# A token mixer stack: initial value of a scan without a copy, and a slot loop written out

## Chip, cores and metric

One core of one Trainium2 chip. The metric is device time in microseconds of one execution of the program. Kernels are written per engine: TensorE (PE in the profile, its weight loads PEld), VectorE (DVE), ScalarE (ACT), GpSimd (POOL) and the sync engine (SP), each with an instruction stream of its own, ordered against the others by semaphores that the kernel's author places by hand.

## What is computed

The input x has shape (4, 2048, 256): 4 streams, 2048 tokens, 256 features. Four residual layers follow each other.

```
x = x + attn_a(layernorm(x))       # linear recurrence over tokens, per head, then RMS norm and o_w
x = x + ffn(layernorm(x))          # W, plus the one of four low-rank branches that a router picks
x = x + attn_b(layernorm(x))       # attention over the 4 streams, per token and head
x = x + ffn(layernorm(x))
```

The first layer is the recurrence S = lam * S + k v^T, o = q S. As q and k do not depend on the token, it comes down to y[t] = lam * y[t-1] + x[t] for each feature and stream, with a constant gain behind it. It is this y that has to be carried from one block of tokens to the next.

## The kernel before, in words

The 2048 tokens are cut into NB = 16 blocks of 128. A block goes through five stages (numbers 4, 3, 2, 1, 0 in the code, the oldest block in stage 0). A **slot** t holds stage k of block t + k - 1 for every k, interleaved by hand: each engine has a function `slot` that lists its pieces in order, with `if on[k]` before each. Slots run from -3 to 16; slots 1 to 12 hold all five stages. All data stay in SBUF and PSUM but for one load and one store of 512 KB in each slot, issued by SP.

`run_slots` (L292) drives each engine: slots -3 to 1 are written out; slots 2 to 11 are a loop of five passes of two slots (two, as buffers alternate), `eng.Fori` at L298; slots 12 to 16 are written out again. Inside the loop the numbers that semaphores are compared with (L263 `waiter`) come from registers that are made at the start of a pass (L299), outside they are constants. In the loop `ends` (L278), which adds a wait for the previous user of a PSUM bank, returns at once. At the end of a pass each of the five engines jumps back on its own, so there are four jumps back.

The scan: in stage 4 TensorE transposes the normalised rows XN into the PSUM tile tp (L403), and VectorE runs eight `tensor_tensor_scan` instructions (L1243, 4 streams x 2 halves of the features, 128 tokens each) from tp into Y. Each takes its initial value from one column of the small tile carry. Then VectorE waits for the scans, and copies the last column of Y to carry (L1247); this copy raises the semaphore `scanned`. TensorE waits for `scanned` before it writes tp again: in `o_transposes(1, 3)` (L462), which turns products of the attention in PV, and in the transposes of stage 2 (L403 again, with `ln_T[2]`); ScalarE waits for it before it squares Y (L698), and TensorE before it projects Y (L418).

TensorE's order in this part of a slot, as the source has it at L493 to L529: qkv_group(15), up(0), qkv_group(14), transposes of stage 3 (L403), out_project(0), qkv_group(10), out_project(1) (L470), o_transposes(1, 3) (L462), out_project(2), transposes of stage 2 (L403), which also wait for OT_LO of the transposes before (`oT_kept[1]`, VectorE L1304, itself behind ScalarE's OT_HI at L721). VectorE's order behind the scan: QK products 1 and 2 of the second half (L1320), then OT_LO (L1304). GpSimd at that time runs the products PV of the attention's first half (L962, L970) and then waits for XLT, to form XD (L991).

Of the kernel before, what the change touches and what calls it, by code (L numbers as in the profile page):

```python
# [1 line left out]

# [2 lines left out]

F32 = mybir.dt.float32
# [31 lines left out]
def token_mixer_stack(nc, x, out, ident, same_head, log_decay, qk, norm_w, o_wT, w_qkvT, w_v, w_outT,  # L38
# [6 lines left out]
    with ctx:  # L45
# [32 lines left out]
        W_UP = sb("W_UP", [3 * UP, D], F16)  # L78
        identity16 = sb("identity16", [P, P], F16)
        m_half = sb("m_half", [P, S])  # L80
        carry = sb("carry", [P, ND, S])


        X = [sb(f"X{b}", [P, S, D]) for b in range(2)]
# [175 lines left out]
        NSTAGE = 5  # L260
        FIRST_SLOT, LAST_SLOT = -3, NB

        def waiter(eng, t, at):  # L263

            def wait(s, k, nth=None):
                if t is not None and t + k <= 0:
                    return
                if nth is None:
                    value = at[k] if t is None else min(t + k, NB)
                elif t is None:  # L270
                    value = at[k] * NSTEP - (NSTEP - 1 - nth)
                else:
                    value = (min(t + k, NB) - 1) * NSTEP + nth + 1
                eng.wait_ge(s, value)

            def ends(users, place):  # L278
                if t is None:
                    return  # L280
                for back in range(1, len(users) * (NSTAGE + 1)):
                    turn, u = divmod(place - back, len(users))
                    s, k, *nth = users[u]
                    if 0 <= t + k + turn - 1 < NB:
                        wait(s, k + turn, *nth)
                        return
            return wait, ends

        def stages(t):
            return [t is None or 0 <= t + k - 1 < NB for k in range(NSTAGE)]  # L290

        def run_slots(eng, slot, spread, prepare=None):  # L292
            first, end = 2, NB - 4
            if prepare:
                prepare()
            for t in range(FIRST_SLOT, first):
                slot(t, None, t % 2, t)
            with eng.Fori(first, end - 1, 2) as i:  # L298
                at = {k: eng.snap(i + k) for k in range(spread[0], spread[1] + 2)}  # L299
                slot(None, at, first % 2, i)  # L300
                slot(None, {k: at[k + 1] for k in range(spread[0], spread[1] + 1)}, (first + 1) % 2, i + 1)
            for t in range(end, LAST_SLOT + 1):
                slot(t, None, t % 2, t)

        block = ctx.enter_context(nc.Block())

# [1 line left out]
        @block.sync  # L308
        def _(sp):
            head_loads = [(qk_in[:, :, :], qk), (head_ones, same_head), (decay[:, :], log_decay),  # L310
                          (nw[:, :], norm_w), (identity[:, :], ident), (WO_A[:, :, :], o_wT)]
            out_loads = [(stage_v, w_v), (stage_out[0], w_outT[:, 0:6, :]), (stage_out[1], w_outT[:, 6:NF, :])]
            ffn_loads = [(SIM[:, :], sim), (TEMP[:, :], temp.broadcast_to([PROJ, 1])), (WP[:, :], w_p),
                         (BP[:, :], b_p), (BROW[:, 0:PROJ], b_row.broadcast_to([P, PROJ])),
                         (W_FFN[:, :, 0:D + PROJ + NR], w_ffnT), (LNWB[:, :, :], ln_wb)] + [
                             (up_stage[UP * i:UP * i + NR, :], w_up) for i in range(3)]
            assert (len(head_loads), len(out_loads), len(ffn_loads)) == N_LOADS

            def load(b, par):
                sp.dma_start(X[par][:, :, :], x[:, bass.ds(b * P, P), :].rearrange("s t f -> t s f")  # L320
                             ).then_inc(x_loaded[par], 16)

            def store(b):
                sp.dma_start(out[:, bass.ds(b * P, P), :].rearrange("s t f -> t s f"),
                             X3[:, :, :]).then_inc(stored, 16)
# [8 lines left out]
            def slot(t, at, par, n):  # L334
                wait, ends = waiter(sp, t, at)
                on = stages(t)
                if on[4]:
                    if t is None or t > -3:
                        wait(res_scaled, 2)
                        load(n + 3, (par + 3) % 2)  # L340
                if on[0]:
                    wait(ffn_added[1], 0)
                    store(n - 1)

            run_slots(sp, slot, (0, 2))
            sp.wait_ge(stored, 16 * NB)

        @block.tensor
        def _(pe):
# [140 lines left out]
            def slot(t, at, par, n):  # L490
                wait, ends = waiter(pe, t, at)
                on = stages(t)
                if on[1]:  # L493
                    wait(qkv_kept[9], 1)
# [148 lines left out]
                    wait(oT_kept[1], 1, 2)  # L643
                    gate_T(0)

            run_slots(pe, slot, (0, 3), gains)

        @block.scalar
        def _(act):
# [106 lines left out]
            def slot(t, at, par, n):  # L756
                wait, ends = waiter(act, t, at)
                on = stages(t)

                def x_of(k):  # L760
# [123 lines left out]
                    wait(hgT_done[1], 0)  # L884
                    keep_gT(1)

            run_slots(act, slot, (-1, 3), decay_exponential)

        @block.gpsimd
        def _(pool):  # L890
# [112 lines left out]
            def slot(t, at, par, n):  # L1003
                wait, ends = waiter(pool, t, at)
                on = stages(t)
                if on[2]:
                    settle()
# [112 lines left out]
                    router_logits(0)  # L1120
                restart()

            run_slots(pool, slot, (0, 4))

        @block.vector
        def _(dve):
# [17 lines left out]
            def head_weights():  # L1144

                mark(dve.memset(ones[:, :], 1.0))
                mark(dve.memset(carry[:, :, :], 0.0))
                dve.wait_ge(head_loaded, 16 * N_LOADS[0])
                dve.tensor_tensor(qk_prod[:, :], qk_in[:, 0, :], qk_in[:, 1, :], ALU.mult
                                  ).then_inc(qk_multiplied, 1)  # L1150

                dve.wait_ge(decay_exp, 1)
                link(dve.tensor_scalar(decay[:, :], decay[:, :], 1.0, None, ALU.add))
                link(dve.reciprocal(decay[:, :], decay[:, :]))
                dve.wait_ge(gain_summed, 1)
# [78 lines left out]
            def head_statistics(k, xa, par, n):  # L1234

                dve.wait_ge(x_loaded[par], n * 8 + 8 * (k + 1 - par))
# [12 lines left out]
            def mean_square():  # L1249
                dve.tensor_scalar(MS[:, :], ssq_ps, 1.0 / D, RMS_EPS, ALU.mult, ALU.add  # L1250
# [40 lines left out]
            def add_attn_b(wait, at, r, n, t):  # L1291

                if t is None or t + at > 1:
                    dve.wait_ge(stored, n * 16 + 16 * (at - 1))
# [53 lines left out]
            def slot(t, at, par, n):  # L1348
                wait, ends = waiter(dve, t, at)
                on = stages(t)  # L1350
                summed.clear()

# [12 lines left out]
                    wait(lg_ready[1], 0)  # L1365
                    maximum(1)
                if on[4]:
                    head_statistics(4, x_of(4), (par + 3) % 2, n)
                if on[1]:
                    wait(oT_high[0], 1, 1)  # L1370
                    low_oT(0, 1)
# [81 lines left out]
                if on[1]:  # L1453
                    wait(out_done, 1, 3)
                    wait(res_ready, 1)
                    add_attn_b(wait, 1, R[par], n, t)
                if on[2]:
                    wait(qkv_done[13], 2)
                    product(1, 0)
# [17 lines left out]
                    keep_rest(1)  # L1477
                restart()

            run_slots(dve, slot, (0, 4), head_weights)  # L1480


_IN = ["x", "ident", "same_head", "log_decay", "qk", "norm_w", "o_wT", "w_qkvT", "w_v", "w_outT", "ln_wb",
# [50 lines left out]
```

## Time and profile before

| | us |
|---|---|
| three runs, median (lowest to highest) | 1147.93 (1147.83 to 1148.51) |
| the profiled execution | 1149.12 |
| its span, first to last instruction | 1147.3 |
| mean granted TensorE clock in it | 0.957 of full speed |

How the rows below are read. A row of the page's first part gives busy time, its share of the span, and instructions. A row of the view by stretches gives a stretch, its length, then busy time and number of instructions of PE, PEld, DVE, ACT and POOL, the granted clock, the share of the DMA engines' time and GB/s. A row of waits gives who waited for whom: us in total, times, the longest. A row of durations gives them in ns as least/median/most. A row of a timeline gives start, duration, engine, line, operation, output<-inputs, shapes, count, and in brackets the idle time before it with its releaser. A row of the chain gives start, duration and what. "issue" is time in which an engine waited for nothing that the profile shows. The stretches in the rows of group 2 begin at the first of the eight scans of a slot, so each is one slot long.

### The profile page before, as it was taken

To read this page: it belongs to the slowest core of one execution; us is meant where nothing else is said; L and a number is where in the kernel's file an instruction comes from. 1 tells how busy PE (TensorE), PEld (TensorE's weight loads), DVE (VectorE), ACT (ScalarE), POOL (GpSimd) and SP (SyncE) were. 2 spreads that over 40 slices of the span, in tenths; PEclk is the share of its full clock that TensorE was granted. 3 is DMA by queue.
4 is the path that set the end of the run, shared out by engine and by line. 5 is a ranking of instruction groups with operands and counts; after the bars stand their busy time and mean duration, and the time that the engine had idled before them with its cause. 6 is when DMAs were issued, how large, how long until landed. Compare 5 with 4: busy or idle time off the path is not lost.

```text
span 1147.3 us, 19850 instructions
## 1 busy us (share of the span) xinstructions
PE 1017.4 (89%) x7274; PEld 729.0 (64%) x7274; DVE 913.0 (80%) x1666; ACT 580.5 (51%) x1417; POOL 866.2 (75%) x970
## 2 busy tenths in 40 slices
PE   2458799999998999989998999989999999989873
PEld 2344467676766777666766677666776767666662
DVE  3347989898988888978987888978989898877721
ACT  1345455546474746546473745547464746553312
POOL 1224788889797888879796888879798888896661
PEclk9669899999999999999999999999999999989987
DMA  7000000001000000001000000001000000000000
GB/s 250 1 0 19 19 1 19 20 1 38 1 19 21 19 19 19 19 2 37 1 19 21 19 19 19 19 2 32 7 19 20 20 19 1 20 1 20 1 19 19
DMA packets 20062, 24.13 MB, mean 21 GB/s; under 512 B 1693, under 2 KB 18698, under 8 KB 19850
## 3 DMA queue, kind: packets, MB, share of 16 engines
q1 hardware_dynamic: 19978, 22.91, 6.0%
q8 instruction: 65, 1.06, 0.4%
q14 instruction: 19, 0.16, 0.0%
HBM read 14.52 MB, written 8.39 MB: 20 GB/s over the span
## 4 chain that ended last, share of the span: by engine, by line
PE 70%; DVE 18%; issue 6%; ACT 3%; POOL 2%; DMA 0%; SPq 0%; POOLq 0%; DVEq 0%; ACTq 0%
PE qkv_ps L394 32%; PE tp L462 9%; PE acc L446 7%; PE acc L470 6%; PE acc L418 5%; DVE QK L1320 5%; DVE Y L1243 4%; PE tp L403 4%; PE tp L428 3%; DVE BS L1216 2%; DVE X L1288 2%; PE acc L454 1%; PE acc L477 1%; PE tp L410 1%; PE tp L381 1%
## 5 line engine op out<-in xcount | busy, mean ns | idle before, releaser
L962 POOL TENSOR_TENSOR PV<-V,PR 128x1536 f32<-128x1536 f32 x128 | 352.7, 2761 | 42.0 <-DVE PR L1344 41.6
L1320 DVE TENSOR_TENSOR QK<-K,qkv_ps 128x1536 f32<-128x1536 f32 x128 | 219.7, 1745 | 35.3 <-PE qkv_ps L394 30.8
L1327 DVE TENSOR_REDUCE SC<-QK 128x24 f32<-128x1536 f32 x128 | 221.0, 1738 | 0.0
L970 POOL TENSOR_TENSOR PV<-PV 128x512 f32<-128x512 f32 x128 | 162.3, 1273 | 4.7
L462 PE MATMUL tp<-identity,PV 128*128 128x128 f32 x1024 | 134.4, 277 | 22.4 <-DVE carry L1247 18.8
L394 PE MATMUL qkv_ps<-W_HI,DHI 128*128 128x512 f16 x384 | 147.0, 383 | 2.4 <-DVE QK L1320 1.2
L394 PE MATMUL qkv_ps<-W_LO,DHI 128*128 128x512 f16 x384 | 147.1, 383 | 0.0
L394 PE MATMUL qkv_ps<-W_HI,DLO 128*128 128x512 f16 x384 | 147.0, 383 | 0.0
L462 PEld LDWEIGHTS tp<-identity,PV 128*128 128x128 f32 x1024 | 119.0, 143 | 42.7 <-issue 22.5
L470 PE MATMUL acc<-W_OUT_HI,OT_HI 128*128 128x256 f16 x512 | 139.6, 273 | 0.1
L470 PE MATMUL acc<-W_OUT_LO,OT_HI 128*128 128x256 f16 x512 | 139.6, 273 | 0.0
L470 PE MATMUL acc<-W_OUT_HI,OT_LO 128*128 128x256 f16 x512 | 139.6, 273 | 0.0
L721 ACT ACTIVATE OT_HI<-tp 128x512 f16<-128x512 f32 x128 | 75.7, 591 | 75.8 <-PE tp L462 75.7
L394 PE MATMUL qkv_ps<-W_HI,XH 128*128 128x512 f16 x256 | 99.5, 389 | 13.5 <-issue 12.2
L691 ACT ACTIVATE K<-qkv_ps 128x512 f32<-128x512 f32 x96 | 57.1, 595 | 96.8 <-PE qkv_ps L394 96.8
L1304 DVE TENSOR_TENSOR OT_LO<-tp,OT_HI 128x512 f16<-128x512 f32 x128 | 86.1, 682 | 22.5 <-ACT OT_HI L721 22.5
L394 PE MATMUL qkv_ps<-W_LO,XH 128*128 128x512 f16 x256 | 99.5, 389 | 0.0
L394 PE MATMUL qkv_ps<-W_HI,XL 128*128 128x512 f16 x256 | 99.5, 389 | 0.0
L403 PE MATMUL tp<-identity,XN 128*128 128x128 f32 x384 | 53.9, 287 | 36.5 <-ACT XN L684 25.5
L677 ACT ACTIVATE junk_rows<-X,NM 128x256 f16<-128x256 f32 x128 | 63.4, 500 | 30.2 <-DVE NM L1232 30.2
L403 PEld LDWEIGHTS tp<-identity,XN 128*128 128x128 f32 x384 | 46.2, 148 | 47.1 <-issue 24.2
L718 ACT ACTIVATE hgT<-tp 96x512 f16<-96x512 f32 x32 | 18.9, 592 | 106.9 <-PE tp L435 106.9
(151 smaller groups left out, 2340.7 us busy)
## 6 DMA issues: line engine op xcount, KB each, us to landing
X<-in_x SPq DMA_DIRECT2D x16, 512.0 KB, 3.9
out_x<-X SPq DMA_DIRECT2D x16, 512.0 KB, 2.8
PV<-in_w_qkvT SPq DMA_DIRECT2D x3, 1024.0 KB, 12.0
FFN<-in_w_v SPq DMA_DIRECT2D x1, 1024.0 KB, 5.9
V<-in_w_outT SPq DMA_DIRECT2D x1, 768.0 KB, 6.8
W_FFN<-in_w_ffnT SPq DMA_DIRECT2D x1, 335.0 KB, 3.5
WO_A<-in_o_wT SPq DMA_DIRECT2D x1, 256.0 KB, 3.0
V<-in_w_outT SPq DMA_DIRECT2D x1, 256.0 KB, 8.6
```

The source lines that it names most:

```text
L394: mm = pe.matmul(qkv_ps[QKV_BANK[g]][:, :], a[:, c, i, :], w[:, c, col:col + FH], start=n == 0, stop=n == 3 * ND - 1)
L403: mm = pe.transpose(tp[:, c, s * P:(s + 1) * P], src[:, s, c * P:(c + 1) * P], identity[:, :])
L446: mm = pe.matmul(acc[:, s, :], xT[k][:, c, s * P:(s + 1) * P], w[:, c, 0:D], start=s % 2 == 0 and n == 0, stop=False, skip_group_check=True)
L462: mm = pe.matmul(tp[:, (S * h + i) % 2, q * P:(q + 1) * P], PV[:, i, j, q * P:(q + 1) * P], identity[:, :], is_transpose=True, start=j == ...
L470: mm = pe.matmul(acc[:, s, :], o[:, c, s * P:(s + 1) * P], w[:, c, :], start=n == 0, stop=n == 3 * NF - 1)
L677: a = act.activation(junk_rows[:, s, :], src[:, s, :], ACT.Square, bias=NM[k][:, s:s + 1], accum_out=MS1[k][:, s, 1:2])
L721: act.activation(OT_HI[:, S * h:S * h + S, i * P:(i + 1) * P], tp[:, (S * h + i) % 2, :].rearrange("p (q n) -> p q n", q=NF // 2), ACT.Cop ...
L962: pool.tensor_tensor(PV[:, i, :, :].rearrange("p j (g d) -> p j g d", g=HH), V[h][:, :, :].rearrange("p j (g d) -> p j g d", g=HH), PR[h][ ...
L970: pool.tensor_tensor(PV[:, i, 1, :], PV[:, i, 1, :], PV[:, i, 2, :], ALU.add).then_inc(pv_added[h], 1)
L1304: dve.tensor_tensor(OT_LO[:, S * h:S * h + S, i * P:(i + 1) * P], tp[:, (S * h + i) % 2, :].rearrange("p (q n) -> p q n", q=NF // 2), OT_H ...
L1320: dve.tensor_tensor(QK[i % 2][:, :, :], K[h][:, :, :], qkv_ps[QKV_BANK[g]][:, None, :].broadcast_to([P, NKEY, FH]), ALU.mult).then_inc(qkv ...
L1327: summed[i % 2] = mark(dve.tensor_reduce(SC[h][:, i, 1:4, :], QK[i % 2][:, :, :].rearrange("p j (g d) -> p j g d", g=HH), AX.X, ALU.add))
```

## The change

The scans take their initial value straight from the last column of Y, which still holds the previous block's last token when the scan begins to overwrite Y; the tile carry and the copy are gone, and the last scan raises `scanned`. The loop is gone: all twenty slots are written out, with constants for every wait and for the DMA addresses; `ends` now adds its waits in every slot.

```diff
-        carry = sb("carry", [P, ND, S])
...
-        def run_slots(eng, slot, spread, prepare=None):
-            first, end = 2, NB - 4
+        def run_slots(slot, prepare=None):
             if prepare:
                 prepare()
-            for t in range(FIRST_SLOT, first):
-                slot(t, None, t % 2, t)
-            with eng.Fori(first, end - 1, 2) as i:
-                at = {k: eng.snap(i + k) for k in range(spread[0], spread[1] + 2)}
-                slot(None, at, first % 2, i)
-                slot(None, {k: at[k + 1] for k in range(spread[0], spread[1] + 1)}, (first + 1) % 2, i + 1)
-            for t in range(end, LAST_SLOT + 1):
-                slot(t, None, t % 2, t)
+            for t in range(FIRST_SLOT, LAST_SLOT + 1):
+                slot(t, t % 2)
...
-                mark(dve.memset(carry[:, :, :], 0.0))
+                mark(dve.memset(Y[:, :, :, P - 1:P], 0.0))
...
-                        a = mark(dve.tensor_tensor_scan(
+                        a = dve.tensor_tensor_scan(
                             Y[:, c, s, :], decay[:, c:c + 1].broadcast_to([P, P]),
-                            tp[:, c, s * P:(s + 1) * P], carry[:, c, s:s + 1], ALU.mult, ALU.add))
-                dve.wait_ge(dve_step, a)
-                dve.tensor_copy(carry[:, :, :], Y[:, :, :, P - 1]).then_inc(scanned, 1)
+                            tp[:, c, s * P:(s + 1) * P], Y[:, c, s, P - 1:P], ALU.mult, ALU.add)
+                a.then_inc(scanned, 1)
```

The rest of the diff follows from this: `waiter` loses its register form, `ends` its early return, and the slot functions the arguments `at` and `n`.

## Rows read from the trace of the kernel before

**Rows 1.** The page's first part, TensorE: busy us, share of the span, instructions.

```profile
PE 1017.4 (89%) x7274; PEld 729.0 (64%) x7274; DVE 913.0 (80%) x1666; ACT 580.5 (51%) x1417; POOL 866.2 (75%) x970
```

**Rows 2.** The span cut at the first scan of each slot; six of them.

```profile
301.65:367.57 65.92, 61.06 (x454) 44.05 (x452) 56.24 (x104) 35.54 (x88) 53.75 (x61) 1.00 0.06 18
...
430.13:497.19 67.06, 62.63 (x453) 44.53 (x451) 56.25 (x104) 35.52 (x88) 53.74 (x61) 0.97 0.05 17
...
559.76:627.33 67.57, 62.57 (x455) 44.51 (x453) 56.24 (x103) 35.53 (x88) 53.73 (x61) 0.97 0.06 17
...
689.91:757.10 67.19, 62.50 (x455) 44.50 (x453) 56.24 (x103) 35.52 (x88) 53.74 (x61) 0.97 0.05 17
757.10:819.67 62.57, 60.89 (x455) 44.02 (x453) 56.34 (x103) 35.53 (x88) 53.77 (x61) 1.00 0.06 18
...
882.26:944.99 62.73, 60.88 (x454) 44.05 (x452) 56.21 (x103) 35.53 (x88) 53.73 (x61) 1.00 0.05 18
```

**Rows 3.** Who TensorE's matmuls waited for, whole span: us, times, longest.

```profile
PE tp L462 <- DVE carry L1247: 18.8, 13, 1.5
...
PE qkv_ps L394 <- issue: 12.2, 4, 3.3
...
PE tp L403 <- DVE carry L1247: 6.7, 1, 6.7
...
PE tp L403 <- DVE OT_LO L1304: 3.6, 13, 0.4
```

**Rows 4.** Durations (ns, least/median/most) of the scans, the copy and QK, whole span.

```profile
L1243 DVE TENSOR_TENSOR_SCAN Y<-decay,carry,tp x128: 448/454/480, 18.1 to 947.5; 128x128 f32<-128x128 f32 x128
L1247 DVE COPY carry<-Y x16: 171/2696/2702, 21.2 to 948.0; 128x8 f32<-128x8 f32 x16
...
L1320 DVE TENSOR_TENSOR QK<-K,qkv_ps x128: 1740/1743/1755, 96.9 to 1077.9; 128x1536 f32<-128x1536 f32 x128
```

**Rows 5.** Timelines of VectorE, GpSimd and ScalarE after the scan of slot 11.

```profile
885.28 2.70 DVE L1247 COPY carry<-Y 128x8 f32<-128x8 f32 x1
887.90 3.41 DVE L1320 TENSOR_TENSOR QK<-K,qkv_ps 128x1536 f32<-128x1536 f32 x2
...
885.20 2.76 POOL L962 TENSOR_TENSOR PV<-V,PR 128x1536 f32<-128x1536 f32 x1
...
894.88 1.81 POOL L991 TENSOR_TENSOR XD<-XLT 128x768 f32<-128x768 f32 x1 [2.97 <-ACT XLT L745]
...
885.27 2.08 ACT L732 ACTIVATE XN<-X,NR,RS 128x256 f32<-128x256 f32 x4 [0.59 <-POOL NR L986]
889.23 0.60 ACT L721 ACTIVATE OT_HI<-tp 128x512 f16<-128x512 f32 x1 [1.88 <-PE tp L462]
```

**Rows 6.** The chain that ended last, around two scans (slots 10 and -2).

```profile
819.67 3.00 DVE Y L1243 x8
...
822.72 2.58 issue
...
71.26 0.18 DVE carry L1247
71.44 0.25 issue
```

**Rows 7.** Timeline of TensorE at the same place as group 5: the two waits.

```profile
888.13 1.06 PE L462 MATMUL tp<-identity,PV 128*128 128x128 f32 x8 [1.47 <-DVE carry L1247]
...
892.19 1.06 PE L403 MATMUL tp<-identity,XN 128*128 128x128 f32 x8 [0.38 <-DVE OT_LO L1304]
```

**Rows 8.** TensorE after the first jump (timeline) and after the second (by stretches).

```profile
361.37 0.39 PE L394 MATMUL qkv_ps<-W_HI,XH 128*128 128x512 f16 x1 [3.16 <-issue]
...
489.40:497.19 7.79, 7.77 (x44) 4.98 (x45) 4.13 (x16) 0.56 (x2) 2.49 (x2) 0.78 0.02 4
```

**Rows 9.** Instruction queue, packets and MB: 430.13 to 497.19, then 882.26 to 944.99.

```profile
q8 instruction: 6, 0.10, 0.6%
...
q8 instruction: 3, 0.05, 0.3%
```

More of the change, by code:

```diff
@@ L1 @@
 from contextlib import ExitStack
-import concourse.bass as bass
 from concourse import mybir
@@ L261, in token_mixer_stack, with waiter @@
         FIRST_SLOT, LAST_SLOT = -3, NB
-        def waiter(eng, t, at):
+        def waiter(eng, t):
             def wait(s, k, nth=None):
[L266 to L274, printed above, removed]
+                if t + k > 0:
+                    done = min(t + k, NB)
+                    eng.wait_ge(s, done if nth is None else (done - 1) * NSTEP + nth + 1)
             def ends(users, place):
-                if t is None:
-                    return
                 for back in range(1, len(users) * (NSTAGE + 1)):
@@ L289, in stages @@
         def stages(t):
-            return [t is None or 0 <= t + k - 1 < NB for k in range(NSTAGE)]
-        def run_slots(eng, slot, spread, prepare=None):
-            first, end = 2, NB - 4
+            return [0 <= t + k - 1 < NB for k in range(NSTAGE)]
+        def run_slots(slot, prepare=None):
             if prepare:
                 prepare()
-            for t in range(FIRST_SLOT, first):
-                slot(t, None, t % 2, t)
-            with eng.Fori(first, end - 1, 2) as i:
-                at = {k: eng.snap(i + k) for k in range(spread[0], spread[1] + 2)}
-                slot(None, at, first % 2, i)
-                slot(None, {k: at[k + 1] for k in range(spread[0], spread[1] + 1)}, (first + 1) % 2, i + 1)
-            for t in range(end, LAST_SLOT + 1):
-                slot(t, None, t % 2, t)
+            for t in range(FIRST_SLOT, LAST_SLOT + 1):
+                slot(t, t % 2)
         block = ctx.enter_context(nc.Block())
@@ L319, in load @@
             def load(b, par):
-                sp.dma_start(X[par][:, :, :], x[:, bass.ds(b * P, P), :].rearrange("s t f -> t s f")
+                sp.dma_start(X[par][:, :, :], x[:, b * P:(b + 1) * P, :].rearrange("s t f -> t s f")
                              ).then_inc(x_loaded[par], 16)
             def store(b):
-                sp.dma_start(out[:, bass.ds(b * P, P), :].rearrange("s t f -> t s f"),
+                sp.dma_start(out[:, b * P:(b + 1) * P, :].rearrange("s t f -> t s f"),
                              X3[:, :, :]).then_inc(stored, 16)
@@ L332, in _, with slot @@
                 sp.dma_start(stage_qkv[c], w_qkvT[:, :, c * F:(c + 1) * F]).then_inc(w_staged, 16)
-            def slot(t, at, par, n):
-                wait, ends = waiter(sp, t, at)
+            def slot(t, par):
+                wait, ends = waiter(sp, t)
                 on = stages(t)
                 if on[4]:
-                    if t is None or t > -3:
+                    if t > -3:
                         wait(res_scaled, 2)
-                        load(n + 3, (par + 3) % 2)
+                        load(t + 3, (par + 3) % 2)
                 if on[0]:
                     wait(ffn_added[1], 0)
-                    store(n - 1)
-            run_slots(sp, slot, (0, 2))
+                    store(t - 1)
+            run_slots(slot)
             sp.wait_ge(stored, 16 * NB)
@@ L488, in _, with slot @@
                          (rest_kept[0], 3), (oT_kept[1], 1, 1))
-            def slot(t, at, par, n):
-                wait, ends = waiter(pe, t, at)
+            def slot(t, par):
+                wait, ends = waiter(pe, t)
                 on = stages(t)
@@ L644, in slot @@
                     gate_T(0)
-            run_slots(pe, slot, (0, 3), gains)
+            run_slots(slot, gains)
         @block.scalar
@@ L754, in high_d, with slot @@
                 act.activation(dh[:, :, :, :], XD[:, :, :, :], ACT.Copy).then_inc(dh_ready, 1)
-            def slot(t, at, par, n):
-                wait, ends = waiter(act, t, at)
+            def slot(t, par):
+                wait, ends = waiter(act, t)
                 on = stages(t)
@@ L885, in slot @@
                     keep_gT(1)
-            run_slots(act, slot, (-1, 3), decay_exponential)
+            run_slots(slot, decay_exponential)
         @block.gpsimd
@@ L1001, in low_d, with slot @@
                                    ).then_inc(dl_ready, 1)
-            def slot(t, at, par, n):
-                wait, ends = waiter(pool, t, at)
+            def slot(t, par):
+                wait, ends = waiter(pool, t)
                 on = stages(t)
@@ L1121, in slot @@
                 restart()
-            run_slots(pool, slot, (0, 4))
+            run_slots(slot)
         @block.vector
@@ L1232, in minus_mean, with head_statistics @@
                 dve.tensor_scalar(NM[k][:, :], MS1[k][:, :, 0], -1.0 / D, None, ALU.mult).then_inc(ln_mean[k], 1)
-            def head_statistics(k, xa, par, n):
-                dve.wait_ge(x_loaded[par], n * 8 + 8 * (k + 1 - par))
+            def head_statistics(k, xa, par, t):
+                dve.wait_ge(x_loaded[par], 16 * ((t + k - 1) // 2 + 1))
                 statistics(xa, 0)
@@ L1289, in add_ffn, with add_attn_b @@
                                          ALU.mult, ALU.add).then_inc(ffn_added[k], 1)
-            def add_attn_b(wait, at, r, n, t):
-                if t is None or t + at > 1:
-                    dve.wait_ge(stored, n * 16 + 16 * (at - 1))
+            def add_attn_b(wait, at, r, t):
+                if t + at > 1:
+                    dve.wait_ge(stored, 16 * (t + at - 1))
                 for s in range(S):
@@ L1346, in probabilities, with slot @@
                                   ).then_inc(p_ready[h], 1)
-            def slot(t, at, par, n):
-                wait, ends = waiter(dve, t, at)
+            def slot(t, par):
+                wait, ends = waiter(dve, t)
                 on = stages(t)
@@ L1367, in slot @@
                 if on[4]:
-                    head_statistics(4, x_of(4), (par + 3) % 2, n)
+                    head_statistics(4, x_of(4), (par + 3) % 2, t)
                 if on[1]:
@@ L1455, in slot @@
                     wait(res_ready, 1)
-                    add_attn_b(wait, 1, R[par], n, t)
+                    add_attn_b(wait, 1, R[par], t)
                 if on[2]:
@@ L1478, in slot @@
                 restart()
-            run_slots(dve, slot, (0, 4), head_weights)
+            run_slots(slot, head_weights)
 _IN = ["x", "ident", "same_head", "log_decay", "qk", "norm_w", "o_wT", "w_qkvT", "w_v", "w_outT", "ln_wb",
```

## The prediction, made before the change was run

> **What bounds the kernel now.** I read the page's first part, then cut the span at the starts of the sixteen scans (one for each block of 128 tokens), then listed what TensorE waited for, and last looked at single instructions where it waits. TensorE is the busiest engine, 1017.4 of 1147.3 us [rows 1], but an average over head, steady state and tail doesn't say what sets a slot. The cut does: (a slot is numbered by VectorE's scan; TensorE is one number further on there) once all stages run, one slot takes 62.56 to 62.73 us and holds 60.9 us of busy TensorE at a granted clock of 1.00, while VectorE is busy 56.3 and GpSimd 53.7 [rows 2]. So TensorE works almost without a pause and only 1.7 us of a slot is anything else. Four of the twelve full slots are longer: 65.92, 67.06, 67.57 and 67.19 us [rows 2]. These two things, the 1.7 us in every slot and the 3 to 5 us in four of them, are what a change can take here; below 60.9 us a slot can't go while TensorE's work is what it is.
>
> The list of TensorE's waits names the 1.7 us: 18.8 us in 13 slots before the transposes of L462, ended by the copy into carry (L1247), and 3.6 us in 13 slots before the transposes of L403, ended by OT_LO (L1304) [rows 3]. The last line of that list is for the four long slots: 12.2 us in 4 places before qkv_ps at L394, with nothing to wait for ("issue") [rows 3].
>
> **Part one, the copy.** After eight scans VectorE copies 128x8 numbers. The copy's shortest record is 171 ns, its median 2696 [rows 4]. The single instructions say why: the copy starts at 885.28 and takes 2.70, that is to 887.98; GpSimd's product PV (L962) started at 885.20, just before it, and runs 2.76, to 887.96 [rows 5]. The copy is not slow, it stands until the GpSimd instruction beside it is over. In the first two slots no such product runs, and there it takes 0.17 to 0.18. The chain of waits goes through it: 3.00 us of scans, then 2.58 us of "issue" until the next product can start [rows 6].
>
> The change drops the copy, its wait for the scans to drain, and lets the last scan raise `scanned`. What does that move in a full slot? On VectorE, QK (L1320) starts at 885.3 instead of 887.90 [rows 5], 2.6 us earlier; its key operand and its banks were ready (no idle is marked in front of it). On TensorE, out_project(1) ends at 888.13 - 1.47 = 886.66, after the scans' end at 885.28 plus about 0.2 for the signal; so the wait of 1.47 goes whole, with 1.2 us to spare [rows 5, 7]. Next is the 0.24 to 0.38 us in front of L403. TensorE would now be there 1.47 earlier, at 892.19 - 0.38 - 1.47 = 890.34. It needs the rows XN, done by ScalarE at 885.27 + 2.08 = 887.35, and OT_LO, which needs OT_HI: TensorE's transposes come 1.47 earlier, so OT_HI moves from 889.23 to 887.76 and ends at 888.36; VectorE is through with two QK at 885.3 + 3.4 = 888.7, and OT_LO ends at 889.4 [rows 5, 7]. That is 0.9 us ahead of need: this wait goes too. So 18.8 + 3.6 = **22.4 us** for the 13 slots 0 to 12. As a slot then has no wait of TensorE left, it lasts what TensorE works, 62.6 - 1.7 = 60.9 us.
>
> Does something else become late when TensorE moves up by 1.7 us? After this place every other engine waits for TensorE's results (GpSimd's next work, XD, needs XLT, which needs the transposes of L403), so it moves up with it; GpSimd stands 2.97 us there now, so its older work does not hold it [rows 5]. The new initial value costs nothing that I can find: the scan reads one column per partition as before, only from Y. Bounds: nothing, or a scan that has to wait until the one before it has drained, 0.454 - 0.375 = 0.08 us each (its record against 3.00 / 8, the distance between two) [rows 4, 6], 0.6 us in eight; that stays within the 1.2 us to spare, so it is zero on the path at either end. I take zero.
>
> In the head: slot -1 has the copy at its full length and no products of TensorE to cover it, and the chain goes through the QK behind it. TensorE's wait of 6.7 us in front of L403 [rows 3] ends with the copy but can shrink only until XN is there; VectorE's QK moves by the whole 2.6 and its users with it. Between nothing and 2.6 I take **2.6**, as both QK lie on the chain. Slot -2: copy 0.18 plus 0.25 of signal on the chain [rows 6], of which the signal of the last scan remains, **0.3**; slot -3: 0.1. Part one: 22.4 + 2.6 + 0.4 = **25.4 us**.
>
> **Part two, the loop.** Slots 2 to 11 run as five passes of a loop of two slots, with four jumps back. TensorE's long slots are every second one from the cut at 301.65 on, four in all. In the first, the gate's transposes (L435) end at 361.37 - 3.16 = 358.21 and the next instruction in the program, the first of the next pass (L394), starts at 361.37, 3.16 us later, waiting for nothing [rows 8]. The cost in time is that and what follows: at the other jumps the granted clock is then 0.78 to 0.80 for the next 7.7 us [rows 8] (that of the second jump is shown), where it is 1.00 elsewhere. Taken whole from the slots: 65.92 + 67.06 + 67.57 + 67.19 - 4 x 62.57 = **17.5 us**. The jumps of the other engines show nothing: the slots between are 62.56 to 62.58. Registers for waits and the DMA addresses go as well; slots in the loop and slots written out differ by under 0.2 us [rows 2], so this is worth nothing, and the sync queue, whose loads and stores also lose their register addresses, has no one waiting for it in a full slot.
>
> What it adds: eight more slots of program to fetch (twenty bodies in place of twelve), and a few waits that the loop leaves out (`ends`). Both are already there where TensorE is in its slot 12, which is written out (from 882.26 on): 62.73 us against 62.57, and the 0.16 more is the 0.38 in front of L403 in place of 0.24 [rows 2, 7], a wait that part one removes. Where TensorE isn't stopped, the extra waits pass beside running matmuls. The bounds for the ten slots are thus 0 and 1.6 us; I take 0, since that slot without its waits, 62.73 - 1.47 - 0.38 = 60.9, equals the slots in the loop. Fetching: a slot with a jump shows 6 packets on the instruction queue, the written-out slot 3 [rows 9]; writing out fetches no more, and the page has no "issue" wait of TensorE but the four at the jumps [rows 3].
>
> One page prices a jump otherwise. The Trainium skill, "Advanced Engine Details and Errata", Control Flow Timing, gives a compare-and-branch as about 108 ns; by that figure four jumps would be worth 0.4 us (an estimate), not 17.5, and the sum would end at about 1122. The trace here doesn't bear that out as the whole cost: the gap is 3.16 us.
>
> **The sum.** The profiled execution took 1149.12 us (span 1147.3): 1149.1 - 25.4 - 17.5 = 1106.2. The three runs' median is 1147.93, 1.2 below it, so the time to forecast is **1105 us**. Head before the first scan and the tail without scans stay.
>
> **The rivals.**
> (a) The long slots are not the jump's. The gap in front of the first matmul of a pass would stay at those places, written out or not (a fetch that comes late for some other reason, at the slot's border). Then only part one is gained: 1147.9 - 25.4 = 1122. For it: the gap is a wait for instructions, and the longer program has to be fetched too. Against it: borders between slots inside a pass, and the written-out ones, have none. Chance 6 in 100.
> (b) A wait takes the copy's place: the QK behind the scan is held by GpSimd's PV as the copy was, or something at L403 or further on is late by as much. Then part two alone: 1147.9 - 17.5 = 1130. Against it: QK runs beside all sorts of GpSimd work and its 128 records lie between 1740 and 1755 ns [rows 4]; it is never held. A half-way case, one of the two gains in a slot lost to an unforeseen wait, ends near 1105 + 11 = 1116. Both together 9 in 100.
> (c) Slower: straight-line fetching is not hidden for TensorE. Its place is each packet of instructions in slots 2 to 11, its price what the jump shows, 12.2 / 4 = 3.05 us [rows 3], and 3 packets a slot [rows 9] make 10 x 3 x 3.05 = 92 us: 1105 + 92 = 1197. It turns the sign from 43 / 3.05 = 14 exposed packets on, 1.4 a slot. For it speaks only that ten more slots are straight. Against it: TensorE's slots 1, 12 and 13 are straight and have none [rows 3]. 2 in 100.
> (d) The change does not do what it says: the scan with its initial value in its own output is slow or ordered behind every earlier scan in full, or the jump remains in another form. Up to 3 us more on VectorE in each slot, past the 1.2 to spare, gives 1105 + 13 x 1.8 = 1128. 2 in 100.
>
> **How the numbers follow.** The forecast, both gains nearly whole, has 81 in 100; its own range is 1102 to 1109 (below: another 0.2 us a slot in some slots and a clock that stays up throughout; above: 1.6 us of extra waits and the 2.6 of slot -1 not gained). The range of 8 in 10 must take a part of (b)'s half-way cases: **1101 to 1114**. A difference of 0.2%, 2.3 us, is about what a measurement of this kernel can tell from no change. Faster by more: all cases but (c) and a small part of the rest, 0.97; within: 0.01; slower: 0.02.
>
> **What would show it.** No L1247 in the profile; QK starts within 0.1 us of the last scan's end; no wait of TensorE ended by VectorE's scans or OT_LO in slots 0 to 12; scans 60.9 us apart, all of them, with granted clock 1.00; no "issue" wait of some 3 us in front of L394. Wrong would be: scans further than 61.5 us apart, a new releaser in TensorE's list with more than 0.3 us a slot, or "issue" gaps at any places in the written-out slots.

## The result, and the profile after

The changed kernel takes 1098.81 us (median; 1098.26 to 1100.35 in four runs) against 1147.88 for the kernel before beside it: a ratio of 0.9574, with a 95% interval of 0.9557 to 0.9591. That is 49.1 us less, where 43 were forecast: faster, as said, and below the range of 1101 to 1114.

The waits of TensorE's matmuls over the whole span, the counterpart of [rows 3]. The three largest and, further down, the first that names the scans:

```profile
PE tp L386 <- ACT XN L667: 25.7, 3, 8.7
PE tp L386 <- ACT FFN L667: 14.6, 3, 7.7
PE tp L418 <- POOL hg L940: 11.2, 3, 3.8
...
PE tp L364 <- DVE Y L1226: 5.1, 1, 5.1
```

All four groups of [rows 3] are gone. What is left has at most three occurrences a group, and lies in head and tail. (Lines have moved: L386 is the former L403, L445 the former L462, L453 the former L470, L1226 the scan, L1302 QK, L1286 OT_LO.) Two slots, cut at the first scan as in [rows 2]:

```profile
291.94:352.45 60.51, 60.51 (x455) 44.13 (x453) 53.58 (x103) 35.53 (x88) 53.72 (x61) 1.00 0.06 19
412.96:473.48 60.52, 60.52 (x455) 44.13 (x453) 53.59 (x104) 35.55 (x88) 53.75 (x61) 1.00 0.06 19
```

Every one of the twelve distances from the scans of slot 0 to those of slot 12 is 60.5 us; before there were eight of 62.6 to 62.7 and four of 65.9 to 67.6. TensorE is busy for the whole of a slot, at a granted clock of 1.00. VectorE has 2.7 us less work in a slot, which is the copy. But note the number: 60.51, not the 60.9 of busy time that [rows 2] show and the prediction took for the floor. This is where the missing microseconds lie.

The timelines of VectorE and GpSimd in one slot, for [rows 5]:

```profile
412.96 3.07 DVE L1226 TENSOR_TENSOR_SCAN Y<-decay,Y,tp 128x128 f32<-128x128 f32 x8
415.95 3.39 DVE L1302 TENSOR_TENSOR QK<-K,qkv_ps 128x1536 f32<-128x1536 f32 x2
419.26 0.68 DVE L1286 TENSOR_TENSOR OT_LO<-tp,OT_HI 128x512 f16<-128x512 f32 x1
...
415.98 2.77 POOL L945 TENSOR_TENSOR PV<-V,PR 128x1536 f32<-128x1536 f32 x1
...
423.44 1.81 POOL L974 TENSOR_TENSOR XD<-XLT 128x768 f32<-128x768 f32 x1 [0.74 <-ACT XLT L728]
```

QK starts as the scans end (416.03) and runs its 3.39 us beside GpSimd's PV, which starts at the same moment: the wait did not pass on to QK. GpSimd's stand before XD has shrunk from 2.97 to 0.74 us. And TensorE's timeline, for [rows 7]:

```profile
417.07 0.27 PE L453 MATMUL acc<-W_OUT_LO,OT_HI 128*128 128x256 f16 x1
417.18 0.27 PE L453 MATMUL acc<-W_OUT_HI,OT_LO 128*128 128x256 f16 x1
417.29 1.04 PE L445 MATMUL tp<-identity,PV 128*128 128x128 f32 x8
```

The transposes of PV start 1.26 us after the scans' end, and 0.11 us after the matmul in front of them started, though that matmul's record is 0.27 long. Records of matmuls overlap by 0.16 us here. Now the same place in the kernel before (its second profile, with both waits):

```profile
883.22 0.27 PE L470 MATMUL acc<-W_OUT_HI,OT_LO 128*128 128x256 f16 x1
884.96 1.07 PE L462 MATMUL tp<-identity,PV 128*128 128x128 f32 x8 [1.46 <-DVE carry L1247]
...
888.37 0.27 PE L470 MATMUL acc<-W_OUT_HI,OT_LO 128*128 128x256 f16 x1
888.99 1.07 PE L403 MATMUL tp<-identity,XN 128*128 128x128 f32 x8 [0.35 <-DVE OT_LO L1304]
```

From start to start the first wait costs 884.96 - 883.22 - 0.11 = 1.63 us, where the record's idle says 1.46 (it counts from the end of a record that the next one would have overlapped). The second costs 0.62 - 0.11 = 0.51, where the record says 0.35. A wait of TensorE behind these matmuls costs its idle plus 0.16. A small rest is left: the next matmul starts 0.90 us behind the first transpose where TensorE had waited, 0.87 where it had not, so each wait costs 0.03 more. The sum closes: 1.63 + 0.51 + 2 x 0.03 = 2.20, and that slot is 62.71 us where the changed kernel has 60.51. In the same way 60.89 us of busy time less two overlaps of 0.16 and twice 0.03 is 60.51.

### The profile page after: what moved, and what is told of

The parts are those of the page before. It is cut to its first block, busy times and chain, and to the rows that moved or that the text cites. A ratio compares the mean times of both kernels' runs of the same rounds, so it can differ in the third digit from the quotient of the medians.

```text
span 1096.3 us, 19535 instructions
## 1 busy us (share of the span) xinstructions
PE 1001.8 (91%) x7274; PEld 725.2 (66%) x7274; DVE 874.9 (80%) x1650; ACT 580.5 (53%) x1417; POOL 866.2 (79%) x970
## 4 chain that ended last, share of the span: by engine, by line
PE 87%; DVE 5%; ACT 4%; POOL 3%; issue 1%; DMA 0%; SPq 0%; POOLq 0%; DVEq 0%; ACTq 0%
PE qkv_ps L377 36%; PE acc L453 15%; PE tp L445 10%; PE acc L429 7%; PE tp L386 5%; PE acc L401 5%; PE tp L411 3%; PE acc L437 1%; PE acc L460 1%; PE tp L393 1%; PE tp L364 1%; ACT junk_rows L660 1%; PE tp L418 1%; DVE QK L1302 1%; ACT FFN L667 1%
## 5 line engine op out<-in xcount | busy, mean ns | idle before, releaser
L1302 DVE TENSOR_TENSOR QK<-K,qkv_ps 128x1536 f32<-128x1536 f32 x128 | 219.5, 1744 | 35.4 <-PE qkv_ps L377 30.9
L453 PE MATMUL acc<-W_OUT_HI,OT_HI 128*128 128x256 f16 x512 | 139.7, 273 | 0.1
L453 PE MATMUL acc<-W_OUT_HI,OT_LO 128*128 128x256 f16 x512 | 139.6, 273 | 0.0
L453 PE MATMUL acc<-W_OUT_LO,OT_HI 128*128 128x256 f16 x512 | 139.6, 273 | 0.0
L445 PE MATMUL tp<-identity,PV 128*128 128x128 f32 x1024 | 133.8, 277 | 3.9 <-POOL PV L953 3.9
L445 PEld LDWEIGHTS tp<-identity,PV 128*128 128x128 f32 x1024 | 118.9, 143 | 21.2 <-POOL PV L953 4.5
L1286 DVE TENSOR_TENSOR OT_LO<-tp,OT_HI 128x512 f16<-128x512 f32 x128 | 85.8, 680 | 23.0 <-ACT OT_HI L704 22.9
L386 PE MATMUL tp<-identity,XN 128*128 128x128 f32 x384 | 53.6, 286 | 32.4 <-ACT XN L667 25.7
L386 PEld LDWEIGHTS tp<-identity,XN 128*128 128x128 f32 x384 | 46.9, 148 | 40.0 <-issue 17.4
```

The source lines that it names most:

```text
L386: mm = pe.transpose(tp[:, c, s * P:(s + 1) * P], src[:, s, c * P:(c + 1) * P], identity[:, :])
L445: mm = pe.matmul(tp[:, (S * h + i) % 2, q * P:(q + 1) * P], PV[:, i, j, q * P:(q + 1) * P], identity[:, :], is_transpose=True, start=j == ...
L453: mm = pe.matmul(acc[:, s, :], o[:, c, s * P:(s + 1) * P], w[:, c, :], start=n == 0, stop=n == 3 * NF - 1)
L1286: dve.tensor_tensor(OT_LO[:, S * h:S * h + S, i * P:(i + 1) * P], tp[:, (S * h + i) % 2, :].rearrange("p (q n) -> p q n", q=NF // 2), OT_H ...
L1302: dve.tensor_tensor(QK[i % 2][:, :, :], K[h][:, :, :], qkv_ps[QKV_BANK[g]][:, None, :].broadcast_to([P, NKEY, FH]), ALU.mult).then_inc(qkv ...
```

## The experiments

The parts are told apart best by the stretch from the scans of slot 0 to those of slot 12: twelve distances, free of head and tail. All profiles, in us (the two stretches and the one between them add up to the span of the profiled execution, not to the median):

| kernel | time (median) | from scan 0 to 12 | before it, after it |
|---|---|---|---|
| before | 1147.88 | 768.6 | 176.3, 202.4 |
| before, second time | 1146.76 | 766.5 | 175.2, 203.2 |
| after | 1098.81 | 726.1 | 170.9, 199.3 |
| after, second time | 1099.64 | 726.1 | 172.8, 198.6 |
| copy gone, loop kept | 1119.35 | 743.4 | 171.5, 199.3 |
| copy kept, loop out | 1132.52 | 752.6 | 174.2, 203.3 |
| carry in PSUM, loop kept | 1117.97 | 744.0 | 173.9, 201.2 |
| loop on TensorE only | 1117.37 | 743.6 | 172.5, 199.6 |
| loop on the others only | 1099.99 | 726.1 | 172.3, 201.2 |
| scan signals, copy follows | 1149.42 | 767.0 | 175.4, 204.0 |
| one spare scan | 1098.96 | 726.1 | 172.4, 199.3 |
| six spare scans | 1123.57 | 742.0 | 176.9, 203.4 |
| copy kept, loop out, no added waits | 1131.07 | 751.4 | 176.5, 202.6 |
| one jump | 1106.37 | 731.2 | 174.4, 200.4 |

**The two parts alone.** First the copy gone with the loop kept: the kernel before with the scan's lines of the diff and the old `run_slots`.

> Part one alone: the scans start from Y's last column, the loop of five passes stays. Theory A (the term of the copy was mis-sized: a wait of TensorE costs the idle in its record plus the 0.16 us by which a running matmul's record overlaps the next, and there are two such waits in a slot): slots without a jump 60.5 us apart, time 1147.9 - 13 x 2.06 - 2.9 - 0.4 = 1118 us. Theory B (the copy's term was right, 1.7 us a slot, and the rest of the gain is in the slots written out: no registers, constants in the waits): slots without a jump 60.9 us, time 1122.5.

Ratio to before 0.9755 (0.9733 to 0.9778), 27.8 us less. Slots away from the jumps are 60.51 us: theory A. Two scans in a row, before the first jump:

```profile
232.02 3.07 DVE L1242 TENSOR_TENSOR_SCAN Y<-decay,Y,tp 128x128 f32<-128x128 f32 x8
292.53 3.07 DVE L1242 TENSOR_TENSOR_SCAN Y<-decay,Y,tp 128x128 f32<-128x128 f32 x8
```

(Behind a jump the slot after can be up to 0.9 us longer as well, where the low clock reaches into it.) Theory B's shorter slots by writing out are refuted, as here nothing is written out. The time of 1119.35 lies between the two forecasts and would not have told them apart; the distances do.

Then the loop out with the copy kept; all five engines call `run_slots` with `loop=False`:

```diff
+            if not loop:
+                for t in range(first, LAST_SLOT + 1):
+                    slot(t, None, t % 2, t)
+                return
             with eng.Fori(first, end - 1, 2) as i:
```

> Part two alone: copy kept, all slots written out. Theory A: only the jumps go, 17.5 us, slots stay at 62.6 to 62.7: 1130.5 us. Theory B: written-out slots are shorter as well, 1124 to 1126 us. Both: the granted clock stays at 1.00 through the steady slots. If the head's 2 us before the scan of slot -2 come from the change itself, they show here or in the run with the loop kept; if they are the clock's, they fall as they like.

Ratio 0.9867 (0.9848 to 0.9887), 14.6 us less. The slots stay at 62.70 to 62.72, so only the jumps went, as theory A has it. The time is 2 us above its forecast, and the two parts alone give 27.8 + 14.6 = 42.4 us, where both together give 49.1. In the steady stretch they nearly add up: 25.2 and 16.0 against 42.5, 1.3 missing. The spans of the profiled executions nearly add up too: 33.1 and 17.2 against 51.0 (the table's rows summed). So most of the 6.7 us that the medians miss is not in the profiled executions; it lies within the spread of the runs, which is 4.6 us for the kernel without the copy (1116.08 to 1120.70) and 2.5 to 5.1 for longer series of the kernel before.

**The 1.3 us.** The same kernel, but `ends` adds no waits in slots 2 to 11:

```diff
-                if t is None:
+                if t is None or 2 <= t < NB - 4:
                     return
```

> Part two alone again (copy kept, all slots written out), but in slots 2 to 11 `ends` adds no waits, as in the loop. The two parts alone gave less than both together; in the steady slots 1.2 us of that is the 0.14 us by which every written-out slot with the copy is longer (62.72 against 62.57). Theory (the waits that `ends` adds stand in front of the transposes of XN, where TensorE is stopped, and are worked through after the signal): slots 2 to 11 back at 62.57, time 1.2 to 1.4 us lower than the run with the loop out, about 1131. Rival (the length comes from the written-out code itself, such as fetching): 62.72 stays.

Those slots are 62.59 to 62.61, the steady stretch 1.2 us shorter: as the theory had it, but for 0.03 us. An added wait costs nothing in front of a matmul that isn't stopped (without the copy a slot has 60.51 us in the loop and written out), and 0.12 us in front of one that is: in the waits of TensorE, OT_LO's share is 4.5 us with the added waits and 3.4 without. OT_LO itself is no later: in slot 2 it ends 9.73 us behind the first scan in both kernels, and the transposes of XN start 9.99 us behind it with the added wait and 9.87 without. One wait is added at that place, on a semaphore that is met by the same OT_LO. That TensorE takes it up only after the signal is the reading that fits. Without the copy TensorE isn't stopped there, and the 0.12 goes with the wait. In the steady stretch this makes the parts together worth 1.2 us more than their sum.

**Why the copy took 2.7 us.** The kernel before with one edit:

```diff
-        carry = sb("carry", [P, ND, S])
+        carry = small[:, 496:504].rearrange("p (c s) -> p c s", c=ND)
```

> The kernel before with nothing changed but the place of carry: 8 columns of a PSUM tile in place of SBUF; loop and copy stay. If the copy stands only because GpSimd's PV runs beside it, and a copy that writes PSUM is not held, it takes 0.17 to 0.2 us in every slot, TensorE's two waits go, and the time is that of the run without a copy, near 1118 to 1119 us. If the copy is slow for a reason of its own (the drain, the column it reads, the semaphore), it stays at 2.7 us and the time at 1148.

Ratio 0.9733 (0.9711 to 0.9755): the copy and its drain all still there, and the time is that of the kernel without it. The copy's durations (ns, least/median/most), then one place in VectorE's and GpSimd's timelines:

```profile
L1247 DVE COPY small<-Y x16: 174/174/175, 21.3 to 921.1; 128x8 f32<-128x8 f32 x16
```

```profile
359.72 3.11 DVE L1243 TENSOR_TENSOR_SCAN Y<-decay,small,tp 128x128 f32<-128x128 f32 x8
362.86 0.17 DVE L1247 COPY small<-Y 128x8 f32<-128x8 f32 x1
363.00 3.42 DVE L1320 TENSOR_TENSOR QK<-K,qkv_ps 128x1536 f32<-128x1536 f32 x2
...
362.71 2.76 POOL L962 TENSOR_TENSOR PV<-V,PR 128x1536 f32<-128x1536 f32 x1
```

PV starts 0.15 us before the copy, as it starts just before it in [rows 5], and the copy takes 0.17 in all sixteen slots. So it had been waiting, and what ended that is that it no longer goes from SBUF to SBUF: nothing else was changed. The Trainium skill, "SBUF — State Buffer", section "SBUF: two separate sides", has the rule: VectorE in a mode that uses both ports and GpSimd lock a shared pair for a whole instruction, and the later one blocks; the Trainium skill, "VectorE: DVE Perf Modes", section "Why PSUM operands drop a tier", says why a PSUM operand keeps out of that mode. By these rules the copy should end with PV in SBUF (it did, 887.98 and 887.96 by [rows 5]) and not be held in PSUM; the trace agrees with both.

**Whose jump.** TensorE alone keeps the loop, then all others alone (`loop=False` for the rest, in one call of `run_slots` each):

> The changed kernel, but TensorE alone keeps the loop of five passes (copy gone everywhere, the four other engines written out). Theory A (TensorE's jumps are the whole price of the loop): 1098.8 + 17.5 = 1116 us, with four long slots of 63.8 to 65.5 us. Rival (the price is shared with the jumps of the others, whose instruction fetches coincide): 1105 to 1112 us.

> Mirror of the run with the loop on TensorE alone: ScalarE, VectorE, GpSimd and SP keep the loop of five passes, TensorE is written out; no copy. Theory (only TensorE's jumps cost time, the others' fall into waits): all steady slots 60.5 us, time 1099 to 1100. Rival (an engine with work queued behind its jump reaches TensorE late): each of four slots 0.5 to 3 us longer, 1101 to 1110.

With TensorE alone: 1117.37, ratio 0.9741 (0.9716 to 0.9767), steady stretch 743.6, which is that of the full loop (743.4). With the others alone: 1099.99, ratio 0.9585 (0.9568 to 0.9602), twelve distances of 60.50 to 60.52. TensorE's four jumps are the whole price, 17.3 to 17.5 us, and the jumps of the four other engines are worth nothing. Of the price in the kernel before, 12.2 us is "issue" [rows 3], and the rest, 5.3, is what follows it.

**One jump.** The loop cut to slots 2 to 5 (`first, end = 2, 6`):

> Copy gone; the loop covers slots 2 to 5 only (two passes, one jump back), all else written out. Theory (each jump of TensorE costs a gap of about 3 us and the lower clock after it, 3.3 to 5.2 us in all, and nothing else in the loop costs): one long slot, all others 60.51, time 1098.8 + 4.4 = 1103. Rival (a fixed cost of entering and leaving a loop): over 1106.

One "issue" wait of 3.05 us, and in the steady stretch 731.2 - 726.1 = 5.1 us in three places: 65.26, then 0.14 in the next slot, and 0.23 in the last. So one jump costs 5.1 us where four cost 17.3, 4.3 each, and the slots in which the loop is entered and left are 60.51: no fixed cost shows in the distances. The 0.23 in the last slot has no wait and no low clock beside it and stays unexplained. The time was 1106.37, in the rival's region and 7.6 above the changed kernel; this profile has also 1.6 to 3.5 us more before scan 0 than the two of the changed kernel. That part lies before the loop begins, and its cause is open.

What follows a jump is, most times, the clock. The stretches behind the second jump of the kernel before:

```profile
489.42:493.00 3.58, 3.58 (x11) 1.63 (x12) 0.08 (x1) 0.54 (x2) 0.54 (x1) 0.52 0.02 5
493.00:497.00 4.00, 4.00 (x33) 3.17 (x32) 3.86 (x14) 0.00 (x0) 1.74 (x1) 1.00 0.01 4
```

TensorE stood 2.73 us at "issue" before it; then it ran 3.6 us at a granted clock of 0.52, the lower of its two levels (1.2 of 2.4 GHz), and lost about half of that. Behind the first jump (3.16 us) the clock stayed at 1.00, and that long slot is the shortest of the four, 65.92 us [rows 2].

A page of the Trainium skill prices a compare-and-branch at about 108 ns ("Advanced Engine Details and Errata", Control Flow Timing); four of them would be 0.4 us (an estimate), and the runs show 17.3. Another, "Runtime: NRT & Kernel Launch", Instruction fetch mechanics, says that a taken branch to a page outside the window must wait for that page from memory. The 3 us of "issue" go with this second rule, and so do the 6 packets against 3 of [rows 9]; no run here separates the fetch from the rest of a jump.

**Which wait the slot hangs on.** The scans start from Y and the last one raises the semaphore, but a copy stays behind it:

```diff
+                a.then_inc(scanned, 1)
+                dve.wait_ge(scanned, n + 4 if t is None else t + 4)
+                mark(dve.tensor_copy(carry[:, :, :], Y[:, :, :, P - 1]))
```

> Written out; the scans start from Y and the last one raises the semaphore, but a copy of the last columns (that nobody reads) stays behind it on VectorE. It tells which of TensorE's two waits a slot hangs on. Theory (the chain through VectorE, copy, QK, OT_LO, TensorE's transposes of XN, ends last; the first wait only splits the same delay): TensorE's 1.5 us at the transposes of PV goes, the one at the transposes of XN grows from 0.4 to about 1.9, slots 62.5 us, time 1130 to 1132. Rival (the semaphore's delay is the price): slots of 61.0, time 1106.

TensorE is now free to turn PV at once, and the time is 1149.42, ratio 1.0037 (1.0022 to 1.0052): 0.4% slower than the kernel before, though the loop is gone. The rival is refuted: what the chain through VectorE delays is not won by signalling earlier. The theory had 1130 to 1132 and missed as well, by 18 us. Its place was right, as the waits show:

```profile
PE tp L407 <- DVE OT_LO L1309: 26.2, 13, 2.1
```

and the slots of 62.71 are near the 62.5 forecast. But eight of the twelve distances are 64.37 to 65.37. The stretches around such a wait (TensorE stands from about 437.5 to 439.64 us):

```profile
438.00:440.00 2.00, 0.35 (x3) 0.39 (x4) 2.00 (x3) 0.00 (x0) 1.30 (x1) 1.00 0.00 0
440.00:442.00 2.00, 2.00 (x16) 1.65 (x15) 2.00 (x2) 1.25 (x2) 0.00 (x0) 0.72 0.00 0
442.00:444.00 2.00, 2.00 (x11) 1.45 (x10) 0.62 (x1) 0.19 (x1) 1.66 (x1) 0.50 0.00 0
444.00:446.00 2.00, 2.00 (x14) 1.23 (x13) 0.96 (x5) 0.84 (x1) 2.00 (x3) 0.93 0.00 0
```

The granted clock falls to 0.50 for some 3 us after TensorE stood once for 2.1 us, and a slot pays 1.67 us for it. In the other four slots of the twelve the same pause of 2.0 us left the clock at 1.00, so its length alone does not decide. With the copy kept and the loop out the same delay stood as 1.5 and 0.4 us, 4 us from the one start to the other, and no slot paid for the clock. Two short waits cost 2.2 us there (62.71 against 60.51), the one long wait the same 2.2, or 3.9.

**How much room VectorE has.** In the changed kernel, spare scans are put in front of the signal (one, then six):

```diff
+                for j in range(1):
+                    a = dve.tensor_tensor_scan(
+                        spare[:, j, :], decay[:, 0:1].broadcast_to([P, P]),
+                        tp[:, 0, 0:P], 0.0, ALU.mult, ALU.add)
                 a.then_inc(scanned, 1)
```

> The changed kernel plus one scan more in each slot (from tp into a spare tile that nobody reads) ahead of the semaphore: 0.375 us more on VectorE. The profile after leaves 1.1 us at the first of TensorE's two places and 0.6 to 0.7 at the second. Theory: no change, slots 60.51, 1098.8 to 1100. Rival (VectorE's length in a slot counts in some other way): 0.1 to 0.4 us a slot, 1101 to 1104.

> The same with six spare scans: 2.25 us more on VectorE. The semaphore comes 2.25 - 1.1 = 1.14 late for the transposes of PV, OT_LO 2.25 - 0.56 = 1.69 late for those of XN. Theory (later of the two counts; and each wait costs its idle plus 0.16 us of a record's overlap): slots 60.51 + 1.69 = 62.2 us, while the two idle times in TensorE's records sum to only 1.69 - 0.32 = 1.37; time 1098.8 + 13 x 1.69 = 1121. Rival (records' idle is the whole cost): slots longer by just the sum of the idle times.

One: 1098.96, ratio 0.958 (0.9564 to 0.9596), all distances 60.50 to 60.52; no change. Six: 1123.57, ratio 0.9793 (0.9776 to 0.9809), distances of 61.83. The forecast 62.2 was off since the six are shorter than thought, 1.87 us together:

```profile
427.20 1.95 DVE L1251 TENSOR_TENSOR_SCAN spare<-decay,tp 128x128 f32<-128x128 f32 x6
429.07 3.40 DVE L1327 TENSOR_TENSOR QK<-K,qkv_ps 128x1536 f32<-128x1536 f32 x2
```

The 0.56 in the theory is what OT_LO has to spare in the changed kernel: it ends 0.83 to 0.84 us before the transposes of XN start, and where TensorE does wait for it (added wait included) they start 0.26 to 0.28 us behind that end. The theory's sum is then 1.87 - 0.56 = 1.31 us a slot, and 61.83 - 60.51 = 1.32 were measured. The rule on waits is tested too. TensorE's list has

```profile
PE tp L466 <- DVE spare L1251: 7.9, 13, 0.6
...
PE tp L407 <- DVE OT_LO L1311: 4.4, 13, 0.3
```

12.3 / 13 = 0.95 us of idle a slot for 1.32 us of time; 0.95 + 2 x 0.16 = 1.27, and with 0.03 more for each wait 1.33. Idle alone falls short by the same third of a microsecond as in the prediction.

**Head and tail.** Both kernels a second time:

> The changed kernel itself once more, for the spread of head and tail: the profile taken first had 48.2 us between the scans of slots -3 and -2 and 199.3 us behind the last scan. Theory (what differs there between profiles beyond slot -1 and the last scan's wait is the clock's phase in the head and tail, not the change): these two stretches come out anywhere in 48.2 to 50.3 and 199 to 201.5; the steady slots at 60.51 again. Rival: they repeat to 0.3 us.

> The kernel before once more, for the same. Its first profile had 50.0 and 202.4 us in those two stretches. Theory: 48.4 to 50.3 and 202 to 204, steady slots at 62.57 and jumps of 3.3 to 5 us again. Rival: they repeat to 0.3 us.

The changed kernel: 1099.64 (1097.74 to 1103.54), ratio 0.9588 (0.9568 to 0.9608), again twelve distances of 60.5. From the scans of slot -3 to those of slot -2 it took 49.62 us, where the first profile had 48.18; the kernel before 49.57 after 50.04; the copy kept and the loop out had 48.46, the copy gone and the loop on TensorE 49.49. So this stretch wanders by 1.5 to 2 us whichever part is in, and the 1.9 us that the first two profiles differ there is not the change's. In the tail, the four profiles have 202.4 and 203.2 before and 199.3 and 198.6 after. Their distance of 3.1 to 4.6 is 1 to 2.4 more than slot 12's waits. But over all profiles the kernels whose scans are not followed by a held copy have 198.6 to 201.2 there, and those with it 202.4 to 204.0 (six spare scans, 203.4, left out): the tail wanders by up to 2.6 us from profile to profile, and what is left above slot 12's waits is no larger than that.

## Why the prediction missed, by its own steps

- **The copy waits for GpSimd's PV**, and QK does not take the wait over: shown, by the copy into PSUM (174 ns in all slots) and by QK's record beside PV.
- **Both waits of TensorE go; 1.2 and 0.9 us to spare.** Right: the scans end 1.26 us ahead of need, OT_LO (419.94) 0.84 ahead of the transposes at 420.78. Of this 0.84 only 0.56 can be used, as the signal and the added wait take the rest (0.26 to 0.28 where TensorE does stand). One spare scan costs nothing, six cost what exceeds the spare time.
- **"18.8 + 3.6 = 22.4 us for the 13 slots", and a slot then lasts the 60.9 us that TensorE is busy.** This is the step that failed, by its size. The mechanism held, but the sum took the idle times of the records for the cost. A wait also undoes the overlap of two records, 0.16 us each time, and the busy time of 60.9 holds that overlap as if it were work. A slot gained 62.57 - 60.51 = 2.06 us (2.2 with the added waits), 13 slots 27 us: 4.6 more than forecast. The forecast's sign "scans 60.9 us apart" fell with it: they are 60.5 apart.
- **Slot -1, 2.6 us; slots -2 and -3, 0.4.** From 55.99 and 55.87 to 53.09 and 53.18: 2.7 to 2.9. Right but for 0.2. In slot -2 to -1 the first profiles differ by 0.4, the second by nothing: within the wander.
- **The jumps, 17.5 us.** Right: with the copy gone they cost 17.3 (743.4 against 726.1) and 17.5 on TensorE alone; in the kernel before's second profile 15.4, so the four jumps vary by some 2 us between executions. That the other engines' jumps cost nothing is shown.
- **Nothing for the added waits.** Right in the sum, as they go with TensorE's wait; with the copy kept they cost 1.2 in ten slots.
- **The range.** Its lower end left 0.2 us a slot in some slots for a larger gain. The 4.6 us of the mis-sized term, with the remainder below, took the time 2.2 below it.
- **The rivals.** (a), gaps that stay at the slots' borders: refuted, none is left. (b), a wait in the copy's place: refuted, none of TensorE's is left in a steady slot. (c), straight-line fetching exposed: refuted, no "issue" wait. (d), the scan slowed by its own output as initial value: refuted, 455 ns against 454.

Against the forecast of 43: 4.6 for the term, 0.2 for slot -1, and a remainder of about 1.3, which lies outside the steady slots and is not settled, make the 49.1. It is within what repeats: the second time the changed kernel was 48.0 us below the kernel before beside it (1147.63 - 1099.64).

## What to carry to other kernels

Cost a wait of TensorE from the start of the matmul in front of it to the start of the one that waits, less the usual distance of two such starts; the idle in its record is too short by the overlap, and "busy TensorE" in a stretch with waits is no floor. When one engine is free of pauses for most of a slot, find the chain that ends last at each of its few waits: signalling one of them earlier only moves the delay to the next, and if it gathers in one piece the clock may charge for it again. A small SBUF-to-SBUF copy on VectorE that starts just behind a GpSimd instruction can take as long as that one, as here (2.70 us beside 2.76); an operand in PSUM, or no copy, removed that. And the loop was dear on the one engine that is busy without a pause, 17.3 to 17.5 us for four jumps, and free on the others; that these hide their jumps in their waits is the likely reason, which no run separates.

## Not expected of the hardware

- One pause of TensorE of 2.0 to 2.1 us was enough, in eight of twelve slots, for the granted clock to fall to 0.50 for some 3 us; pauses of 1.5 and 0.4 us, 4 us from start to start, never did in the steady slots. The kernel with the one pause was 17 us slower than the one with the two (1149.42 against 1132.52), 14.4 of them in the steady stretch.
- A second semaphore wait, met by the same signal, costs TensorE 0.12 us behind one that it has to stand for, in front of the transposes of XN, and nothing where TensorE isn't stopped.
- A scan with a constant as initial value takes 394 to 396 ns, one with its initial value in a column of SBUF 454 to 455, whether the column is in a tile of its own or the last of its own output.
